# Decoder layer on one core: an earlier normalisation, a reordered step, split stores, and identity transposes in the feed-forward part

## What was changed

In the self-attention steps VectorE takes the division of the output (`normalise`) one step later and ahead of `shift`, and `residual` ahead of the stages at "b". The statistics and normalisation of a group are placed three steps ahead of its turn, where it was two; most jobs start one or two steps later. A `store` is cut into its parts, each a stage of its own. In the feed-forward part PE does transposes of the identity into a bank that nobody reads, ahead of the first and of the last matmuls, and VectorE takes one more `up` maximum ahead of the first product. `KEPT_BUSY` puts some of these transposes into the last steps of cross attention.

```diff
@@ -55,6 +55,8 @@
 BANKS = {("self", 0): dict(x=1, qc=2, qs=3, kc=4, ks=5, v=6, n=7), ("self", 1): dict(x=0, qc=3, qs=4, kc=6, ks=5, v=7, n=7)}
 SPARE_BANK = 7
 
+KEPT_BUSY = {13: 3, 14: 5}
+
 
 def schedule():
 
@@ -65,10 +67,10 @@
         at[engine].setdefault(phase + (place,), []).append(stage)
 
     def self_job(g, s):
-        put("vector", s - 2, "a", "statistics", "self", g)
-        put("scalar", s - 2, "b", "deviations", "self", g)
+        put("vector", s - 3, "a", "statistics", "self", g)
+        put("scalar", s - 3, "b", "deviations", "self", g)
         for half in range(2):
-            put("vector", s - 2 + half, "b", "normalise", "self", g, half)
+            put("vector", s - 3 + half, "b", "normalise", "self", g, half)
         put("tensor", s, "b", "turn", "self", g)
         put("vector", s, "a", "copy_xT", "self", g)
         for n in range(2):
@@ -86,16 +88,21 @@
         put("vector", s + 6, "b", "split_norms", g)
         put("scalar", s + 7, "b", "middle_norms", g)
         put("vector", s + 7, "b", "join_norms", g)
-        put("sync", s + 8, "b", "store", "self", g)
+        put("sync", s + 5, "a", "store", "self", g, 0)
+        put("sync", s + 7, "a", "store", "self", g, 1)
+        put("sync", s + 8, "a", "store", "self", g, 2)
+        put("sync", s + 8, "b", "store", "self", g, 3)
 
     def cross_part(kind, g, s, late):
 
 
         put("scalar", s + late, "b" if late else "m", "high", kind, g, 0)
         put("vector", s + 2 * late, "b", "remainder", kind, g)
-        put("scalar", s + 1 + 2 * late, "m", "middle", kind, g, 0)
+        put("scalar", s + 1 + 2 * late, "m" if late else "b", "middle", kind, g, 0)
         put("gpsimd", s + 2 + late, "a", "low", kind, g, 0)
-        put("sync", s + 3 + late, "b", "store", kind, g)
+        put("sync", s + 2, "a", "store", kind, g, 0)
+        put("sync", s + 3 + late, "a", "store", kind, g, 1)
+        put("sync", s + 3 + late, "b", "store", kind, g, 2)
 
     def ctx_job(g, s):
         late = 0.5 if s >= SELF_UNITS else 0
@@ -106,10 +113,11 @@
 
     def xq_job(g, s):
         late = 0.5 if s >= SELF_UNITS else 0
-        put("vector", s - 2, "b" if late else "a", "statistics", "xq", g)
-        put("scalar", s - 2 + 2 * late, "b", "deviations", "xq", g)
+        first = s - 3 + late
+        put("vector", first, "b" if late else "a", "statistics", "xq", g)
+        put("scalar", first + 2 * late, "b", "deviations", "xq", g)
         for half in range(2):
-            put("vector", s - 2 + 2 * late + half * (1 - late), "b", "normalise", "xq", g, half)
+            put("vector", first + 2 * late + half * (1 - late), "b", "normalise", "xq", g, half)
         put("gpsimd", s, "b", "bias_x", g)
         put("tensor", s, "b", "turn", "xq", g)
         put("vector", s + late, "b" if late else "a", "copy_xT", "xq", g)
@@ -121,17 +129,18 @@
     put("vector", 0, "b", "split_norms", 1)
     put("scalar", 1, "m", "middle_norms", 1)
     put("vector", 1, "b", "join_norms", 1)
-    put("sync", 1, "b", "store", "self", 1)
-    self_job(2, 2)
-    self_job(3, 10)
-    ctx_job(0, 18)
-    xq_job(0, 21)
-    ctx_job(1, 24)
-    xq_job(1, 27)
-    ctx_job(2, 35)
-    xq_job(2, 38)
-    ctx_job(3, 41)
-    xq_job(3, 45)
+    for part in range(4):
+        put("sync", part // 3, "b", "store", "self", 1, part)
+    self_job(2, 3)
+    self_job(3, 12)
+    ctx_job(0, 20)
+    xq_job(0, 23)
+    ctx_job(1, 26)
+    xq_job(1, 29)
+    ctx_job(2, 36)
+    xq_job(2, 39)
+    ctx_job(3, 42)
+    xq_job(3, 46)
     for i in range(3):
         put("vector", 47.5 + i / 2, "b", "weight_steps", i)
     put("gpsimd", 49.5, "b", "dequantise")
@@ -140,6 +149,8 @@
         put("scalar", 54.5 + 2 * m, "b", "copy_weights", m)
     for b in range(B):
         at["tensor"].setdefault(("cross", max(CROSS_UNITS + 4 + b // 2, 4 * b + 18), "b"), []).append(("turn_h", b))
+        if b in KEPT_BUSY:
+            at["tensor"]["cross", 4 * b + 18, "b"].append(("keep_busy", KEPT_BUSY[b]))
     return at
 
 
@@ -224,7 +235,7 @@
         def walk(engine, eng):
 
             stages, self_step, cross_step = projection[engine](eng), self_attention[engine](eng), cross_attention[engine](eng)
-            stages = dict(stages, turn_h=lambda b: feed["turn_h"](eng, b))
+            stages = dict(stages, turn_h=lambda b: feed["turn_h"](eng, b), keep_busy=lambda n: feed["keep_busy"](eng, n))
 
             def taken(*key):
                 for stage, *args in SCHEDULE[engine].get(key, ()):
@@ -243,7 +254,8 @@
         @block.sync
         def _(sp):
             projection["load"](sp)
-            projection["sync"](sp)["store"]("self", 0)
+            for part in range(4):
+                projection["sync"](sp)["store"]("self", 0, part)
             self_attention["load"](sp, 0)
             self_attention["load"](sp, 1)
             walk("sync", sp)
@@ -396,21 +408,20 @@
         sp.dma_start(t["w_ffn"][:, 2, :], a["w_down"]).then_inc(t["ffn_loaded"], 16)
 
     def sync(sp):
-        def store(K, g):
+        def store(K, g, p):
             rows, sides = rows_of[K], sides_of[K]
-            for p, done in enumerate((high_done, middle_done, low_done)):
-                for n, s in enumerate(sides):
-                    sp.wait_ge(done[K], ways[K] * g + n + 1)
-                    src = part_of(K, g, p)[:, n, :].rearrange("p (b s) -> p b s", b=GB)
-                    for slot in (p, p + PARTS) if s == 1 and copied[p] else (p,):
-                        sp.dma_start(rows[g * GB:(g + 1) * GB, s, slot * HD:(slot + 1) * HD, :, :].rearrange("b d h s -> (d h) b s"),
-                                     src).then_inc(stored[K][g], 16)
-            if K == "self":
+            for n, s in enumerate(sides if p < PARTS else ()):
+                sp.wait_ge((high_done, middle_done, low_done)[p][K], ways[K] * g + n + 1)
+                src = part_of(K, g, p)[:, n, :].rearrange("p (b s) -> p b s", b=GB)
+                for slot in (p, p + PARTS) if s == 1 and copied[p] else (p,):
+                    sp.dma_start(rows[g * GB:(g + 1) * GB, s, slot * HD:(slot + 1) * HD, :, :].rearrange("b d h s -> (d h) b s"),
+                                 src).then_inc(stored[K][g], 16)
+            if p == PARTS:
                 sp.wait_ge(npart_done, g + 1)
                 for s, r0 in ((0, QROWS), (1, (2 * PARTS - 1) * HD + PARTS)):
                     sp.dma_start(rows[g * GB:(g + 1) * GB, s, r0:r0 + PARTS, :, :].rearrange("b r h s -> (r h) b s"),
                                  npart[NC * s:NC * s + PARTS * H, :].rearrange("p (b s) -> p b s", b=GB)).then_inc(stored[K][g], 16)
-            if K == "ctx" and g + 2 < NG:
+            if K == "ctx" and p == PARTS - 1 and g + 2 < NG:
                 sp.wait_ge(q_ready["ctx"], g + 1)
                 sp.wait_ge(v_ready["ctx"], g + 1)
                 context(sp, g + 2)
@@ -1031,10 +1042,10 @@
         def step(u, taken):
             taken("a")
             maxima(u - 1)
+            normalise(u - 5)
             shift(u - 1)
+            residual(u - 6)
             taken("b")
-            residual(u - 6)
-            normalise(u - 4)
         return step
 
     return dict(load=load, sync=sync, vector=vector, tensor=tensor, scalar=scalar, gpsimd=gpsimd)
@@ -1410,6 +1421,8 @@
     RING = (2, 5, 6, 0, 1, 3, 4)
     RED = 7
 
+    IDLE_BANK = 5
+
     PIECES = ((0, 4, 0), (4, 4, 1), (8, 4, 2), (12, 2, 3), (14, 2, 4))
 
     CUTS = ((0, 2), (2, 2), (4, 4), (8, 4), (12, 4))
@@ -1444,6 +1457,12 @@
         pe.wait_ge(t["h_ready"], b + 1)
         nc.tensor.transpose(ps[:, HBANK[b // GB], (b % GB) * S:(b % GB + 1) * S], h[:, b, :], t["ident"][:, :]).then_inc(hT_ready, 1)
 
+    def keep_busy(pe, n):
+
+
+        for _ in range(n):
+            nc.tensor.transpose(ps[:, IDLE_BANK, 0:128], t["ident"], t["ident"])
+
     def sync(sp):
         for i, (b, n, _) in enumerate(PIECES):
             sp.wait_ge(y_done, i + 1)
@@ -1459,6 +1478,7 @@
 
         pe.wait_ge(*t["weights_kept"])
         to_all(NORM)
+        keep_busy(pe, 14)
         for k in range(3 * UNITS):
             m, c, g = (0, 1, 1)[k // UNITS], k % UNITS // NTG, k % NTG
             if k < NTG:
@@ -1471,9 +1491,12 @@
             if k == 2 * UNITS + 2:
                 to_all(UP)
         to_all(GS)
-        to_all(OUT)
         made = [b + n for b, n in CUTS]
         pe.wait_ge(up_int, UNITS)
+        pe.wait_ge(o_done, FC)
+        keep_busy(pe, 8)
+        to_all(OUT)
+        keep_busy(pe, 12)
         for b, n, bank in PIECES:
             for i in range(n):
                 pe.wait_ge(o_int, 1 + [b + i < end for end in made].index(True))
@@ -1582,9 +1605,9 @@
         dve.tensor_scalar(ints["gate"][:, 0, :], gate[:, 0, :], mul[:, GATE:GATE + 1], None, ALU.mult).then_inc(gate_int[0], 1)
         dve.tensor_scalar(unit[:, GS:GS + 1], step_[:, GATE:GATE + 1], 2.0 ** -16, None, ALU.mult).then_inc(unit_set, 1)
```

(6 more changed lines are left out.)

## What the kernel has to compute

```python
x = x + self_attn(_layernorm(x))            # RoPE; scores = qk*qk / (|q|^2 + |k|^2 - 2 qk + EPS), scaled, causal, softmax, @ Wo
x = x + cross_attn(_layernorm(x), ctx)      # biases, softmax(qk / sqrt(8)) in a band of +-64, @ Wo + bo
x = x + ffn(_layernorm(x))

def ffn(x):                                 # act_qdq: to 16-bit integers by the maximum over the whole tensor, and back
    x = act_qdq(x)
    up, gate = act_qdq(x @ deq(w_up).T), act_qdq(x @ deq(w_gate).T)
    gate = act_qdq(gate * fixed_qdq_u16(sigmoid(gate)))
    return act_qdq(gate * up) @ deq(w_down).T
```

## The kernel as it stood

| what | value |
|---|---|
| median of 3 runs | 392.66 us (391.7 to 393.22) |
| profiled execution, own time | 393.35 us |
| its span in the trace | 391.5 us |
| mean granted TensorE clock | 0.891 |
| busy: PE, DVE, ACT, POOL | 299.2, 299.7, 250.5, 171.8 us |
| chain that ended last | PE 49%, DVE 27%, issue 9%, ACT 8%, POOL 5% |

### Profiler output for the unedited kernel

How to read it: one execution, slowest core, us unless ns; L and a number is a source line. 1 busy time by engine, 2 the same in 40 slices (tenths; PEclk the granted TensorE clock), 3 DMA queues, 4 the chain that set the end, 5 groups by cost and what they waited for, 6 DMA issues and landing times.

```text
span 391.5 us, 9288 instructions
## 1 busy us (share of the span) xinstructions
PE 299.2 (76%) x3371; PEld 201.0 (51%) x3371; DVE 299.7 (77%) x649; ACT 250.5 (64%) x466; POOL 171.8 (44%) x175
## 2 busy tenths in 40 slices
PE   0746498858887587679898989899999779873067
PEld 0323265536565465557666755567676534331066
DVE  7755677867779867755789988898889567999972
ACT  1235769947998698595456756677676654957050
POOL 9144769985799869868002213281111301300000
PEclk9978569959999699695999999999999989988559
DMA  7446573463448565444131452534240000000003
GB/s 235 137 117 181 140 183 117 131 162 96 125 123 215 142 174 149 123 102 134 27 95 65 129 152 53 150 101 124 62 122 3 3 0 0 0 0 1 0 2 107
DMA packets 48845, 38.97 MB, mean 100 GB/s; under 512 B 36992, under 2 KB 41984, under 8 KB 48800
## 3 DMA queue, kind: packets, MB, share of 16 engines
q1 hardware_dynamic: 48800, 38.38, 35.6%
HBM read 28.15 MB, written 10.22 MB: 98 GB/s over the span
## 4 chain that ended last, share of the span: by engine, by line
PE 49%; DVE 27%; issue 9%; ACT 8%; POOL 5%; DMA 1%; DVEq 0%; POOLq 0%; SPq 0%; ACTq 0%
PE banks L1161 8%; PE banks L534 6%; PE banks L1173 5%; PE banks L845 4%; PE banks L1468 4%; PE banks L1144 3%; DVE F_part L1522 3%; PE banks L1481 3%; PE banks L1147 3%; POOL S_score L966 3%; PE banks L829 3%; DVE h L446 2%; PE banks L862 2%; DVE F_sig L1609 2%; DVE F_prod L1551 2%
## 5 line engine op out<-in xcount | busy, mean ns | idle before, releaser
L966 POOL TENSOR_TENSOR S_score<-S_score,S_recip 128x768 f32<-128x768 f32 x32 | 58.2, 1818 | 21.7 <-ACT S_recip L922 21.0
L1306 DVE TENSOR_REDUCE C_rowmax<-banks 128x4 f32<-128x512 f32 x64 | 43.7, 683 | 3.4 <-PE banks L1147 3.0
L976 POOL TENSOR_SCALAR_AFFINE_SELECT S_score<-S_score 64x512 f32<-64x512 f32 x64 | 42.7, 668 | 6.8 <-POOL S_score L966 0.2
L1228 ACT ACTIVATE C_probT<-banks 128x512 f32<-128x512 f32 x64 | 38.2, 596 | 7.7 <-PE banks L1161 6.2
L1220 ACT ACTIVATE S_recip<-banks,C_rowmax 128x128 f32<-128x128 f32 x64 | 23.6, 369 | 29.4 <-DVE S_recip L1315 29.2
L1161 PE MATMUL banks<-early,S_recip 128*128 128x128 f32 x256 | 41.9, 286 | 0.3 <-ACT S_probT L929 0.3
L829 PE MATMUL banks<-S_krows,S_qrows 78*64 78x128 bf16 x768 | 32.3, 242 | 8.4 <-ACT S_score L915 5.6
L929 ACT ACTIVATE S_probT<-banks 128x768 f32<-128x768 f32 x32 | 26.4, 823 | 17.4 <-PE banks L845 17.4
L1468 PE MATMUL banks<-F_hT,wT 128*128 128x512 f32 x72 | 34.9, 643 | 2.9 <-DVE F_hT L1569 2.2
L1315 DVE TENSOR_TENSOR S_recip<-C_rowmax,banks 128x384 f32<-128x384 f32 x64 | 35.0, 548 | 0.9
L908 ACT ACTIVATE S_recip<-banks,eps_scaled 128x768 f32<-128x768 f32 x32 | 29.1, 909 | 9.7 <-PE banks L829 9.6
(11 more groups left out here) (155 smaller groups left out, 677.3 us busy)
## 6 DMA issues: line engine op xcount, KB each, us to landing
S_krows<-rows_self SPq DMA_DIRECT2D x32, 288.0 KB
S_qrows<-rows_self SPq DMA_DIRECT2D x16, 288.0 KB
S_qrows<-rows_cross SPq DMA_DIRECT2D x16, 288.0 KB
S_krows<-rows_cross SPq DMA_DIRECT2D x16, 288.0 KB
rows_self<-P_self_part SPq DMA_DIRECT2D x32, 128.0 KB, 2.7
rows_cross<-P_cross_part SPq DMA_DIRECT2D x32, 128.0 KB, 3.7
x_sb<-in_x SPq DMA_DIRECT2D x4, 256.0 KB, 5.6
context<-in_ctxT SPq DMA_DIRECT2D x4, 256.0 KB, 4.9
```

The source lines that it names most:

```text
L966: pool.tensor_tensor(s, s, recip[:, n % 2, :, :, :], ALU.mult).then_inc(mul_done, 1)
L976: pool.affine_select(out=part, in_=part, compare_op=ALU.is_ge, fill=MASKED, base=0, pattern=[[0, 2 * PAIRS], [-1, HALF]], channel_multipli ...
L1228: act.activation(probT[n % 2][:, :, :], p_t[n % 2][:, :, :], ACT.Exp, scale=-1.0 / SQRT_HD).then_inc(exp_done, 1)
L1306: dve.tensor_reduce(rowmax[n % 2][:, :], p_s[n % 2][:, :, :], AX.X, ALU.max).then_inc(max_done, 1)
```

## On the chip

Faster: a run takes 3.9% less time than it did.

The changed kernel takes 377.79 us (376.16 to 378.27, 4 runs) against 392.89 us before; the ratio is 0.9614, 95% interval 0.9577 to 0.965. The profiled execution took 378.27 us, its span is 376.5 us against 391.5 us. Medians here leave out executions in a slower state: one of the kernel with the old starts (387.99 us), one of that with the later stores whole (382.23) and some of the kernel before (398 to 401).

The account below looks back on a forecast made before the run. The prediction took a chain with PE's matmuls starting at a low clock to bound the feed-forward part, and waits between engines self attention; 392.7 - 4 - 4 gave 384.5 us, range 379 to 390.

Parts of the forecast that it names:

- self attention: Self-attention steps: no engine is full, waits between engines make the step; one more step of slack gains about 4 us.
- The step that failed: Self attention: of 33 us of waits by VectorE and PE, most would come back as other waits, leaving about 4 us.
- five sixths busy: Self attention, steady stretch: ScalarE and GpSimd already busy for about five sixths, so most of 33 us of waits would return.
- VectorE's wait of 20.7 us: Self attention: VectorE waits 20.7 us for the turned output; one more step of slack was to shorten this.
- The feed-forward part: Bound by a chain whose two big PE matmul stretches begin at a low clock; identity transposes gain some 4 us.
- The first matmuls: Feed-forward opening: 28 matmuls of 512 columns take 12.3 us at full clock, where they took 13.72.
- The last ones: Last feed-forward product: 96 matmuls of 128 columns take about 10.6 us at full clock, where they took 13.06.
- The spreading of the last maximum: Feed-forward part: the small matmul that spreads the last maximum gets about 0.3 us shorter with the clock up.
- Moving one maximum: Feed-forward part, on VectorE: changes nothing, since VectorE is busy there either way.
- The stores: The spread stores lie off the path, so no gain was counted for them.
- Cross attention: Cross attention stays bound by PE, so no gain was counted there.

## Review

### Why the prediction was wrong on the size

The direction was right, and the range missed: 384.5 us with 379 to 390 was forecast, 377.8 was measured. Most of the error is one term of the sum: self attention, put at about 4 us, ended 11.7 us sooner.

- **The main cause of the outcome.** Groups of rows are normalised one step further ahead of their turn, the point where PE transposes them. Before, PE waited 12.5 us in four turns for normalised rows, and 0.2 us after. With the normalisation two steps ahead again and all else changed, PE waited 8.5 us for them and the kernel took 387.5 us, 9.7 more than the changed one. Such a wait held up the scores behind it: behind the longest (4.89 us) the next unit of scores started 8.00 us after the one before, where an unhindered one follows after 3.43, and PE's matmuls ran at about half speed for a while.
- **It needs company.** The earlier normalisation alone left the kernel before at 393.4 us: PE's wait for the rows halved to 5.7 us, and what some units gained others lost. With VectorE's reordered step beside it but the old job starts the kernel took 382.9 us, and one 3.5 us wait of group 2 was left; with the later starts but the old step it took 379.6 us. How much of the 382.9 is due to the starts is not settled: another kernel measured on that chip was slower in self attention than the same program elsewhere.
- **The step that failed.** The prediction added up the waits of VectorE for the turned output (20.7 us) and of PE for normalised rows (12.5 us), and let most of both come back as other waits, since it took ScalarE and GpSimd to be five sixths busy (by the trace 0.81 and 0.80 of the time from 36 to 182 us). VectorE's wait did come back. PE's did not: it went, and that one step of lead was worth the 9.7 us above. The guess of 4 us rested on no row. The idle time of ScalarE and GpSimd, about 28 and 29 us before, was a bound that left room for 11.7 us; how much of it would go, no row of the kernel before showed.
- **VectorE's wait of 20.7 us was the wrong one to count.** With VectorE's new order alone in the kernel before, it fell to 1.7 us and the time stayed at 392.9 us: VectorE waited 20.7 us for GpSimd instead, where it had been 7.9, and PE 16.4 us for the output that VectorE divides. With the old order put back into the changed kernel the wait returned to 19.6 us and the kernel took 379.6 us, 1.8 more by the medians and 4.2 by the profiled executions.
- **The feed-forward part, forecast at 4 us, gave 3.1.** The first matmuls took 12.28 in place of 13.72 us, as forecast. The last ones took 12.02 in place of 13.06, not 10.6: PE still ran at a granted clock of 0.50 through the transposes ahead of them. In other kernels with the same transposes they took 11.0 to 12.0 us, without them 13.5; 11.0 was at a granted clock of 1.00 throughout, so that 10.6 was itself too low. The spreading of the last maximum, forecast to get 0.3 us shorter, stayed at 0.8 us. Moving one maximum, put at nothing because VectorE was taken to be busy there, gave 0.6 us: VectorE had been waiting 0.9 us for the sigmoid.
- **The stores were rightly left out of the sum.** With all of them whole again at their old places the kernel took 377.7 us.
- **Cross attention stayed as it was**, as forecast: from GpSimd's last multiplication in self attention to the first matmul of the feed-forward part it was 134.07 us before and 133.90 after.

### What to carry to other kernels

In a pipeline over several engines, take the idle time of the busiest engines as a bound of what better placement can give, and ask of each wait whether it goes or only moves to another engine. VectorE's 20.7 us moved; PE's smaller 12.5 us went and was paid. The list of waits alone did not tell them apart, taking each change out of the full one did. Parts of a placement can be worth nothing alone and much together, so undo them one at a time from the full change as well as adding them one at a time to the kernel before.

### What the runs showed of the hardware

PE's granted clock fell in pauses and came back after PE had worked again. After the pause of 4.89 us six transposes took 1.47 us in place of 0.81, and the granted clock from 83.9 to 93.0 us was 0.67. With the pause of 2.2 us ahead of the first feed-forward matmuls filled, the granted clock in them was 1.00; it was 0.89 in the kernel before and 0.87 with all identity transposes taken out. Ahead of the last matmuls PE had stood still for 14 us. The 5.30 us of transposes and spreading that follow ran at 0.50 (1.2 GHz) in the profiled run, the first 2.5 us of the matmuls at 0.57 and the rest at 1.00. With all stores whole the same transposes stood there, and those matmuls ran at 1.00 from their start. The Trainium skill, "TensorE: Matmul & The Clock Gate", section "What's actually happening", says that the lower clock is the default and that activity releases it; the trace agrees, with 0.50 behind the pause of 14 us and 1.00 once PE had worked.

VectorE's normalisation of a 128x128 block takes 328 ns at best and 342 ns in the median. In the kernel with the normalisation ahead alone, two of them stand in these rows, VectorE's first and GpSimd's behind it (timeline):

```profile
...
81.54 2.79 DVE L447 TENSOR_SCALAR h<-x_sb,P_meanvar,P_rstd 128x128 f32<-128x128 f32 x2
...
```
```profile
...
81.33 1.16 POOL L627 TENSOR_TENSOR P_self_part<-P_rest_self,P_self_part 128x512 bf16<-128x512 f32 x1
82.44 1.81 POOL L967 TENSOR_TENSOR S_score<-S_score,S_recip 128x768 f32<-128x768 f32 x1
...
```

They took 1030 and 1840 ns and ended just after GpSimd's two instructions, at about 82.6 and 84.3 us. The Trainium skill, "SBUF — State Buffer", section "Who interferes with whom", states that a VectorE `tensor_scalar` in a two-port mode and a GpSimd instruction shut each other out for a whole instruction. The trace fits that, but no run here shows which mode the normalisation used or took GpSimd's instructions away. If it is so, these two were late partly because they stood behind GpSimd. In the kernel before no normalisation took longer than 847 ns.

Two kernels with the same program up to the last steps of cross attention, run on two chips, differed by 4.2 us in the stretch of self attention. The kernel before did not differ between those chips (392.5 and 392.4 us), and whether the chip was the cause is not shown.
